# Four groups in place of three take the maximum by absolute values, and three roundings change engine

**Trace summary.** The page is one execution under the profiler, slowest core; times in us unless marked ns, Lnnn a source line. Parts: engine busy times, 40 slices in busy tenths (PEclk is TensorE's granted clock), DMA queues, the critical chain, the costliest instruction groups (busy, mean ns, idle before and its releaser), DMA issues.

```text
span 419.5 us, 8459 instructions
## 1 busy us (share of the span) xinstructions
PE 323.5 (77%) x3273; PEld 269.3 (64%) x3273; DVE 292.4 (70%) x562; ACT 250.9 (60%) x380; POOL 124.6 (30%) x193
## 2 busy tenths in 40 slices
PE   7789846779869999997817999999998000079997
PEld 7577635457758888886607888877887000068886
DVE  5689987694695575664988434448999999865331
ACT  1465746785647767667677433349986699743330
POOL 7503620684663599654412700000000000000000
PEclk9999968898999999999977999999999655559999
DMA  9991144081552344500000000000000000001111
GB/s 180 369 366 81 38 143 148 0 181 34 108 109 60 74 98 101 109 2 4 0 1 2 2 0 0 0 0 0 0 0 1 0 0 0 0 13 52 50 52 50
DMA packets 21478, 25.45 MB, mean 61 GB/s; under 512 B 9105, under 2 KB 18322, under 8 KB 21410
## 3 DMA queue, kind: packets, MB, share of 16 engines
q1 hardware_dynamic: 17698, 24.32, 21.8%
q10 hardware_dynamic: 3712, 0.60, 1.1%
q0 software_dynamic: 32, 0.03, 0.0%
HBM read 12.59 MB, written 4.46 MB: 41 GB/s over the span
## 4 chain that ended last, share of the span: by engine, by line
PE 40%; DVE 34%; ACT 13%; issue 5%; DMA 3%; POOL 2%; SPq 2%; ACTq 0%; POOLq 0%; DVEq 0%
PE ps L1742 11%; PE ps L1716 11%; PE ps L1561 5%; PE ps L1549 4%; DVE arena L1301 4%; DVE mxs L1305 4%; DMA arena<-in_x 3%; DVE arena L1147 3%; ACT arena L873 3%; DVE negm L1141 3%; ACT arena L865 2%; DVE st L983 2%; DVE mxs L1310 2%; DVE mxs L1001 2%; POOL arena L532 2%
## 5 line engine op out<-in xcount | busy, mean ns | idle before, releaser
L1716 PE MATMUL ps<-arena 128*128 (+1 forms) x384 | 89.1, 393 | 0.8 <-ACT arena L827 0.8
L1716 PEld LDWEIGHTS ps<-arena 128*128 128x128 f32 x384 | 72.5, 190 | 17.0 <-ACT arena L827 2.0
L827 ACT ACTIVATE arena<-ps 128x544 f32 (+1 forms) x48 | 29.7, 623 | 34.6 <-PE ps L1716 34.5
L1742 PE MATMUL ps<-arena 128*128 128x256 f32 x204 | 47.2, 396 | 2.8 <-ACT arena L885 2.8
L1742 PEld LDWEIGHTS ps<-arena 128*128 128x128 f32 x204 | 40.7, 200 | 9.2 <-ACT arena L885 3.1
L1141 DVE TENSOR_REDUCE negm<-ps 128x8 f32<-128x544 f32 x32 | 23.0, 718 | 33.8 <-PE ps L1538 33.8
L717 ACT ACTIVATE arena<-arena,sc 128x544 f32<-128x544 f32 x32 | 23.9, 748 | 33.7 <-DVE arena L1147 33.7
L1549 PE MATMUL ps<-ident,arena 128*68 128x128 f32 x256 | 34.2, 278 | 7.2 <-ACT arena L724 7.2
L1561 PEld LDWEIGHTS ps<-arena 128*64 128x64 f32 x1024 | 32.5, 138 | 6.6 <-issue 6.6
L1266 DVE TENSOR_REDUCE mxs<-arena x24 | 17.3, 720 | 27.9 <-ACT arena L827 27.9
L1561 PE MATMUL ps<-arena 128*64 128x17 f32 x1024 | 35.6, 211 | 0.5 <-ACT arena L732 0.5
(11 more groups left out here) (222 smaller groups left out, 685.3 us busy)
## 6 DMA issues: line engine op xcount, KB each, us to landing
arena<-arena SPq DMA_DIRECT2D x64, 136.0 KB, 3.0
arena<-in_x SPq DMA_DIRECT2D x3, 768.0 KB, 11.4
h<-token_scratch SPq DMA_DIRECT2D x1, 2176.0 KB, 9.6
out<-h SPq DMA_DIRECT2D x17, 128.0 KB, 1.7
arena<-in_txt SPq DMA_DIRECT2D x1, 1024.0 KB, 11.3
token_scratch<-in_txt SPq DMA_DIRECT2D x1, 1024.0 KB, 9.9
arena<-in_L_tok_W_mlp SPq DMA_DIRECT2D x3, 256.0 KB, 6.2
arena<-in_L_attn_Wqkv SPq DMA_DIRECT2D x1, 768.0 KB, 9.3
```

The source lines that it names most:

```text
L827: act.activation(dst[:, 2 * m:2 * m + 2, bass.ds(GT * n, GT)], ps[:, 2 * m:2 * m + 2, 0:GT], ACT.Copy).then_inc(sem(f"{which}_out"), 1)
L1716: ins = mm(ps[:, 2 * m + a, 0:GT], w[:, c, P * (2 * m + a):P * (2 * m + a + 1)], x2T[:, c, bass.ds(GT * n, GT)], start=c == 0, stop=c == D ...
L1742: ins = mm(ps[:, t % 4, 0:D], up[:, c, P * t:P * (t + 1)], downT[:, c, :], start=c == 0, stop=c == MC - 1)
```

**Starting point.**

| | us |
|---|---|
| median of 3 runs (lowest, highest) | 419.78 (418.95, 420.16) |
| the profiled execution, its span | 421.31, 419.5 |
| busy PE, DVE, ACT, POOL | 323.5, 292.4, 250.9, 124.6 |
| share of PE and of DVE in the chain that ended last | 40%, 34% |
| `rh` known (start of the first rounding of gated values) | 339.72 |
| first and last maximum of the products start | 342.82, 364.28 |
| first down-projection matmul starts | 369.70 |

**Computes.**

```python
def act_qdq(x):                       # one scale for the whole tensor
    qmax = 2.0 ** 15 - 1.0
    scale = jnp.maximum(jnp.max(jnp.abs(x)) / qmax, 1e-12)
    return jnp.clip(jnp.round(x / scale), -qmax - 1.0, qmax) * scale
x = act_qdq(x)
up = act_qdq(x @ lpbq_dequant(w_up).T)
gate = act_qdq(x @ lpbq_dequant(w_gate).T)
sig = fixed_qdq_u16(jax.nn.sigmoid(gate))
gate = act_qdq(gate * sig)            # "gated values" below
o = act_qdq(gate * up)
return o @ lpbq_dequant(w_down).T
```

**Change tried.** ScalarE takes the absolute values of groups 4 to 7. The rounding of group 1 of the gated values goes from ScalarE to VectorE, that of groups 6 and 7 of the up values from ScalarE to GpSimd, behind its last weight work and behind the counts of `hid`. The product of group 4 is formed between the output roundings. Buffers for two more absolute values are added.

```diff
-        HID_ORDER = (1, 2, 5, 3, 6, 4, 7)
-        MAGS = (5, 6, 7)
+        HID_ORDER = (4, 2, 5, 3, 6, 7)
+        MAGS = (4, 5, 6, 7)
...
             for part in range(4):
                 ffn_weight(2, part)
+            pool.wait_ge(sem("ru"), 1)
+            for n in (6, 7):
+                pool.wait_ge(sem("hid"), n + 1)
+                u = group(up, n)
+                pool.tensor_scalar(u, u, C["ru"], MAGIC, ALU.mult, ALU.add).then_inc(sem("up_y_pool"), 1)
...
                 act.activation(g, g, ACT.Identity, bias=C["magic"], scale=C["rh"]).then_inc(sem("hid_y"), 1)
-                if n == 3:
-                    up_y(6)
-                if n == 6:
-                    up_y(7)
                 if n in MAGS:
                     k = MAGS.index(n)
-                    magnitude(n, gate, "hid_y", 2 * k)
-                    magnitude(n, up, "up_y", 2 * k + 1)
+                    magnitude(n, gate, 2 * k)
+                    magnitude(n, up, 2 * k + 1)
...
             for n in range(NBG - len(MAGS)):
+                if n == 1:
+                    g = group(gate, 1)
+                    V.tensor_scalar(g, g, C["rh"], MAGIC, ALU.mult, ALU.add).then_inc(sem("hid_y0"), 1)
                 product(n)
                 product_max(n)
-                if n >= 2:
+                if n >= 1:
                     magnitude_max(n + 3)
+            magnitude_max(7)
...
                 prod_y(t)
-                if t in (2, 4, 6):
-                    product(MAGS[t // 2 - 1])
+                if t in (1, 3, 5, 7):
+                    product(MAGS[t // 2])
```

More of the change, by code:

```diff
@@ L239, in program @@
         SIGS = len(sig)
-        HID_ORDER = (1, 2, 5, 3, 6, 4, 7)
-        MAGS = (5, 6, 7)
-        mag = [at(52224 if k == 5 else 65280 + 6528 * k, MC * GT) for k in range(6)]
+        HID_ORDER = (4, 2, 5, 3, 6, 7)
+        MAGS = (4, 5, 6, 7)
+        mag = [at(65280 + 6528 * k, MC * GT) for k in range(5)] + [at(52224 + 6528 * k, MC * GT) for k in (0, 1)]
+        mag.append(ffn_w.rearrange("p k f -> p (k f)")[:, 0:MC * GT])
         def x8_text(t):
@@ L862, in _, with magnitude @@
             act.wait_ge(sem("ru"), 1)
-            def magnitude(n, src, done, k):
-                act.wait_ge(sem(done), HID_ORDER.index(n) + 1 if src is gate else n + 1)
+            def magnitude(n, src, k):
+                if src is gate:
+                    act.wait_ge(sem("hid_y"), HID_ORDER.index(n) + 1)
+                elif n < 6:
+                    act.wait_ge(sem("up_y"), n + 1)
+                else:
+                    act.wait_ge(sem("up_y_pool"), n - 5)
                 act.activation(mag[k].rearrange("p (m n) -> p m n", m=MC), group(src, n), ACT.Abs,
@@ L1338, in product @@
                 u = group(up, n)
-                dve.wait_ge(sem("up_y"), n + 1)
-                if n:
+                if n < 6:
+                    dve.wait_ge(sem("up_y"), n + 1)
+                else:
+                    dve.wait_ge(sem("up_y_pool"), n - 5)
+                if n > 1:
                     dve.wait_ge(sem("hid_y"), HID_ORDER.index(n) + 1)
                 else:
-                    dve.wait_ge(sem("hid_y0"), 1)
+                    dve.wait_ge(sem("hid_y0"), n + 1)
                 V.scalar_tensor_tensor(u, u, MAGIC, ints(n), ALU.subtract, ALU.mult).then_inc(sem("prod"), 1)
```

**Effect.** Run time went down by 0.66%.

The changed kernel takes 417.86 us (median of ten runs, 417.28 to 418.99) against 420.69 us of the kernel before (ten runs; its first three had a median of 419.78). The ratio is 0.9934 (95% interval 0.991 to 0.9959): 2.8 us faster, 1.7 to 3.8 by the interval. The profiled execution took 418.99 us with a span of 417.2, 2.3 us under the span before.

What follows compares the result with a forecast made beforehand. ScalarE and VectorE together were taken to bound the stage before the down projection, TensorE the projection to the end. Maxima 1.8 us sooner, the projection starting 1.7 us sooner, GpSimd and fourth product free: 418.1 us, range 417.0 to 419.3.

Steps and rivals of the forecast that it cites:

- The main cause: From the gated values' scale to the last product maximum, ScalarE and VectorE both relieved: maxima end near 364.3, not 366.1 us.
- the fourth product: Moved into the down projection ahead of the third output rounding; its 1.85 us hide while TensorE works at half clock.
- GpSimd's cost: GpSimd's two up roundings of 1632 columns, 1.6 to 2.5 us each, cost nothing in themselves.
- the strongest way to a slower kernel: GpSimd's roundings hold up VectorE at 331 to 338 us, two of 1.6 us: 421.2 us; chance of slower 0.09.
- Its own reason for no cost: GpSimd's roundings begin at about 331 and 336 us and are first read after 350.
- the length of the down projection: TensorE runs the down projection to the end, so it all starts 1.7 us sooner, clock rising 6 us after start.
- an unmoved clock: If TensorE's clock rose at the old moment, half the gain would be lost: 418.9 us.

**Why the prediction was right in its time, and which step of it was off.**

**The main cause, as predicted and shown.** Between the scale of the gated values and the down projection ScalarE and VectorE were both nearly full, and the stage ends when both are through. The change relieves both: the last maximum of the products starts 22.91 us after that scale in place of 24.56, and from the scale to the projection's first matmul the trace shows 28.33 us in place of 29.98, 1.64 us less, where 1.7 to 1.8 was forecast. Each part alone falls short. With the two up roundings on GpSimd and nothing else the stage got 0.89 us shorter, because VectorE then set the end; with four groups by absolute values and VectorE's rounding but the up roundings left on ScalarE it got 1.5 us longer, because VectorE then waited 2.90 us for ScalarE, and the kernel was slower than before (ratio 1.0062, 1.002 to 1.0104). Only together do both engines end within 0.1 us of each other. Whether VectorE needs both of its parts, the fourth group and the rounding of group 1, was not run apart. The one step that adds work to the projection, the fourth product, hid as forecast: the projection's 204 matmuls run without a gap.

**GpSimd's cost.** It was forecast at 1.6 to 2.5 us per rounding, off the path; it was 1.63 us, and nothing on VectorE grew. That was not a matter of course: the prediction gave as the strongest way to a slower kernel that GpSimd holds up VectorE, at 3.2 us. Its own reason for no cost, that the results are read late, does not cover this. With GpSimd's two waits on the gated products taken out, the results were read as late, and yet a VectorE rounding grew from 1.01 to 2.04 us and the scale came 1.02 us later; the ratio went from 0.9934 to 0.9966, with intervals that overlap. The waits put GpSimd's work under VectorE's maximum reductions, where both kept their lengths (1.63 and 1.85 us); the prediction priced the rival but gave no reason against it, so that GpSimd cost nothing was in part luck.

**The step that was off: the length of the down projection.** The prediction took it as unchanged, with a clock that rises 6 us after the start, and feared that an unmoved clock would cost half of the gain. In the profiled execution TensorE's clock rose (from 1.2 to 2.4 GHz) not later but sooner against the start: 4.20 us after it, where it had been 5.86 in the kernel before, and the projection took 46.35 us in place of 47.17. This term of the sum was set to zero and measured -0.82 us. That the clock and not the new order of work made it is shown by the lengths in all the traces. With idle matmuls ahead of the projection the kernel before ran it at full clock from its first matmul, in 44.30 us. The changed kernel with its up roundings put back on ScalarE has the new order too, and with a late rise it took 47.15. In every trace 44.30 plus half the time spent at half clock gives the measured length within 0.06 us:

| kernel | clock rises after start, us | 44.30 + half of it | measured |
|---|---|---|---|
| before | 5.86 | 47.23 | 47.17 |
| changed | 4.20 | 46.40 | 46.35 |
| changed, up roundings on ScalarE | 5.81 | 47.21 | 47.15 |
| before, up roundings on GpSimd | 3.28 | 45.94 | 45.89 |
| changed, GpSimd without the two waits | 2.88 | 45.74 | 45.70 |
| changed, idle matmuls ahead of the projection | 0.60 | 44.60 | 44.58 |

**The size of the gain.** The forecast of 418.1 us is 0.2 from the measured 417.86, but it was reckoned from 419.78, the median of three runs; the ten runs of the comparison have 420.69. So the gain is 2.8 us (1.7 to 3.8) where 1.7 was forecast, and that the two times lie so close is luck: a base 0.9 us too low and a gain 1.1 us too small nearly cancel. 1.64 us of the gain are the shorter stage. The clock gave 0.82 us in the one pair of profiled executions; whether it gives as much in every execution was not settled, since each kernel left one trace, and in 35 executions of the kernel before the mean granted clock of the whole span ran from 0.891 to 0.922. That an earlier start always brings an earlier rise is not shown.

**What to carry to other kernels.**

Where two engines share a stage and both are nearly full, add up each engine's work to the stage's end: moving work off one of them is worth only the smaller slack (0.89 of 3.3 us here) until the other is relieved as well. When work goes to GpSimd, look at which VectorE operations it will run beside; here the waits that placed it under one-input reductions made it free, and without them it put 1.02 us on the chain. What a stage ahead of TensorE gains is paid out at the end with a clock that may rise sooner or later, so compare stretches of the trace before believing a difference of under 1 us.

**What the runs showed of the hardware.**

- GpSimd rounds 1632 float32 columns in 1.63 us and VectorE in 1.01 to 1.07; ScalarE does six in 9.94, 1.66 each. A GpSimd rounding that began under a two-input VectorE product took 3.08 us, and a VectorE rounding that began under GpSimd's took 2.04.
- Where TensorE had been waiting at half clock, the clock rose between 2.88 and 5.86 us after the start of the same uninterrupted projection (five traces). The Trainium skill, page "TensorE: Matmul & The Clock Gate", section "What's actually happening", says that the number of matmuls run at the lower level varies from run to run of one kernel. The spread here is between kernels, one trace each, so whether it is of that kind is not shown.
- In the changed kernel with idle matmuls ahead of the projection the granted clock was 1.00 from 362 to 368 us, with TensorE idle for 1.38 and 0.98 us in between. It fell to 0.50 near 368, while 24 idle matmuls ran, and rose again at 371.40. In the kernel before with a like filling, and waits of 1.14 and 1.50 us, it stayed at 1.00 from 364 us into the projection. What made the difference is not shown.
